# Causal mask partly carried inside the score product of a split-precision attention

### What is the reference?

```python
def _L0_attn_ref(x, Wq, Wk, Wv, Wo, bo):
    q = (x @ Wq.T).reshape(b, n, H, HD).transpose(0, 2, 1, 3)   # H = 16, HD = 8
    ...
    q = _rope(q)
    k = _rope(k)
    i = jnp.arange(n)                                           # n = 256
    add_mask = jnp.where(i[:, None] >= i[None, :], 0.0, NEG).astype(x.dtype)   # NEG = -10000
    scores = jnp.einsum('bhqd,bhkd->bhqk', q, k) * SCALE + add_mask
    attn = jax.nn.softmax(scores, axis=-1)
    out = jnp.einsum('bhqk,bhkd->bhqd', attn, v)
    out = out.transpose(0, 2, 1, 3).reshape(b, n, H * HD)
    return out @ Wo.T + bo
```

### What was edited?

For a causal layer the low-by-low place no longer holds the low parts. In q it holds 1 for queries of the first tile (below 128) and 0 for the others; in k it holds 0 for keys of the first tile and -10000/8 for the others. Over 8 channels this adds -10000 where the query lies in the first tile and the key in the second. These constants are loaded once, by eight transfers at the start, into the spread tiles; the second spread read of a causal block then writes 32 partitions in place of 64. The mask products that are left are four of 128 columns a round, where there were two of 256 and two of 128. The small weights are now issued behind these constants. The product of the low parts is no longer part of the first attention's scores.

```diff
--- before.py
+++ after.py
@@ -49,14 +49,15 @@
     turn = np.zeros((P, P))
     turn[p ^ 1, p] = np.where(p % 2 == 0, -1.0, 1.0)
     c["turn"] = turn
+
+    c["early"] = np.tile(np.arange(N) < P, (P, 1))
+    c["late"] = np.tile(np.where(np.arange(N) < P, 0.0, -10000.0 / HD8), (P, 1))
     for layer, (cos, sin) in enumerate((rope_tables()[0:2], rope_tables()[2:4])):
         c[f"cosk{layer}"], c[f"sink{layer}"] = cos, sin
         c[f"cosq{layer}"], c[f"sinq{layer}"] = cos * QK_SCALE[layer], sin * QK_SCALE[layer]
     c["ones"] = np.ones((P, P))
     c["before"] = p[:, None] < p[None, :]
-    k = np.arange(N)
-    c["future0"] = np.where(k[None, :] > p[:, None], -25.0, 0.0)
-    c["future1"] = np.where(p[None, :] > p[:, None], -25.0, 0.0)
+    c["future"] = np.where(p[None, :] > p[:, None], -25.0, 0.0)
     own = np.zeros((P, TB, 8))
     for t in range(TB):
         own[p, t, (t * P + p) // 32] = 1.0
@@ -351,10 +352,11 @@
                                    ks[b % 2][rows, h // 4, :], start=(t == 0 or not causal), stop=not causal,
                                    skip_group_check=causal)
             if causal:
+
                 for e in range(2):
-                    pe.matmul(S(p, e)[:, 0:N], c.mask400, c.future0, start=False, stop=True, skip_group_check=True)
-                    mm = pe.matmul(S(p, e)[:, N + P:2 * N], c.mask400, c.future1, start=False, stop=True,
-                                   skip_group_check=True)
+                    for t in range(TB):
+                        mm = pe.matmul(S(p, e)[:, t * (N + P):t * (N + P) + P], c.mask400, c.future, start=False, stop=True,
+                                       skip_group_check=True)
             mm.then_inc(scored.sem, 1)
 
         def turn(p, e):
@@ -589,6 +591,8 @@
             pool.tensor_tensor(lo, rot[:, :], hi.bitcast(F32), ALU.subtract).then_inc(parted.sem, 1)
 
         def lay(b, j):
+            if b == 0:
+                pool.wait_ge(*table_in)
             pool.wait_ge(*landed[j](32 * (b + 1) - 1))
             if b >= 2:
                 pool.wait_ge(*scored((b - 1) * PB - 1))
@@ -616,6 +620,7 @@
     def sp_program():
 
 
+
         wide = GQ * N
         for b in range(NB8):
             if b == B:
@@ -632,7 +637,10 @@
                 if b:
                     sp.wait_ge(*laid(2 * (b - 1) + j))
                 for n in range(2):
-                    if j == 0:
+                    if n and layer(b)[3]:
+                        src = bass.AP(tensor=box, offset=wide * (1 - j), ap=[[2 * wide, ROW], [1, wide]])
+                        dst = bass.AP(tensor=spreads[j], offset=wide, ap=[[4 * wide, ROW], [1, wide]])
+                    elif j == 0:
                         src = bass.AP(tensor=box, offset=n * wide, ap=[[2 * wide, ROW], [0, 2], [1, wide]])
                         dst = bass.AP(tensor=spreads[j], offset=n * wide, ap=[[2 * wide, 2 * ROW], [1, wide]])
                     else:
@@ -2922,10 +2930,9 @@
         w1, w2 = shared[:, 0:4, :], shared[:, 4:8, :]
         pairs += [(w1, a["L1_ffn_W1"].rearrange("(t p) d -> p t d", p=P)), (w2, a["L1_ffn_W2"].rearrange("p (t d) -> p t d", d=D))]
         late = where["sel"][0]
-        table_in = c.load("table", (table[:, 0:late - skip], const[:, skip:late]))
-        small_in = c.load("small", *pairs)
-        mask400, future0, future1 = eb("mask400", [P, P], BF16), eb("fut0", [P, N], BF16), eb("fut1", [P, P], BF16)
-        c.mask400, c.future0, c.future1 = mask400[:, :], future0[:, :], future1[:, :]
+        small = pairs
+        mask400, future = eb("mask400", [P, P], BF16), eb("future", [P, P], BF16)
+        c.mask400, c.future = mask400[:, :], future[:, :]
 
         w2l, pairs = {}, []
         for k in ("L2_attn_Wq", "L2_attn_Wk", "L2_attn_Wv", "L2_attn_Wo", "L2_ffn_Ws1", "L2_ffn_Ws3", "L2_ffn_Ws2"):
@@ -2944,11 +2951,16 @@
                   (w3e[:, :, :], a["L2_ffn_W3"].rearrange("e d h -> d e h")),
                   (w2e[:, :, :], a["L2_ffn_W2"].rearrange("(q e) h d -> (e h) q d", e=2))]
         pairs.append((table[:, late - skip:width - skip], const[:, late:width]))
+        eights = ExitStack()
+        t8 = Tiles8(nc, lambda k, s, dt=F32: eights.enter_context(nc.sbuf_tensor(f"sb_{k}", s, dt)))
+        wide = GQ8 * N
+        last_places = [(bass.AP(tensor=t8.spread[j], offset=3 * wide + g * N, ap=[[4 * wide, ROW8], [1, N]]),
+                        c.const(k)[0, :].partition_broadcast(ROW8)) for j, k in enumerate(("early", "late")) for g in range(GQ8)]
+        table_in = c.load("table", (table[:, 0:late - skip], const[:, skip:late]), *last_places)
+        small_in = c.load("small", *small)
         for eng in (pe, act, dve, pool):
             eng.wait_ge(*kept_in)
 
-        eights = ExitStack()
-        t8 = Tiles8(nc, lambda k, s, dt=F32: eights.enter_context(nc.sbuf_tensor(f"sb_{k}", s, dt)))
         w1s = {k: wsq[f"L1_attn_W{k}"][:, :] for k in "qkv"} | {"o": wsq["L1_attn_W0"][:, :]}
         with ExitStack() as first:
             xb = lambda k, s, dt=F32: first.enter_context(nc.sbuf_tensor(f"opening_{k}", s, dt))
@@ -2957,8 +2969,7 @@
 
             def make_masks():
                 dve.tensor_scalar(mask400[:, :], c.ident, 400.0, None, ALU.mult)
-                dve.tensor_copy(future0[:, :], tab("future0"))
-                dve.tensor_copy(future1[:, :], tab("future1")).then_inc(masks.sem, 1)
+                dve.tensor_copy(future[:, :], tab("future")).then_inc(masks.sem, 1)
 
             opening = Opening(c, xb, t8, x, xnT, x_in, weights_in, small_in, {k: wsq[f"L0_attn_W{k}"][:, :] for k in "qkvo"}, w1s,
                               {"q": bq[:, 0:1], "k": bk[:, 0:1]},
```

### What does the profiler show before the change?

The page is one execution under the profiler, slowest core; times in us unless marked ns, Lnnn a source line. Parts: engine busy times, 40 slices in busy tenths (PEclk is TensorE's granted clock), DMA queues, the critical chain, the costliest instruction groups (busy, mean ns, idle before and its releaser), DMA issues.

```text
span 3340.0 us, 74516 instructions
## 1 busy us (share of the span) xinstructions
PE 3139.0 (94%) x25141; PEld 2386.4 (71%) x25141; DVE 2572.4 (77%) x5708; ACT 2426.8 (73%) x7208; POOL 1981.2 (59%) x1915
## 2 busy tenths in 40 slices
PE   6999999998699988999989999999999999999997
PEld 5777777766588868788777777776777777676675
DVE  7888999976877776366467887787787788778776
ACT  6888898874355547536448888888888888888885
POOL 3423322322255544525328888888888888888884
PEclk8999999999799999999989999999999999999999
DMA  4222322200000010200100000000000000000000
GB/s 122 74 75 71 127 85 81 81 20 7 1 1 1 1 47 2 70 13 20 42 14 2 1 2 2 2 1 2 2 1 2 2 2 1 2 2 1 2 2 26
DMA packets 67782, 84.51 MB, mean 25 GB/s; under 512 B 7568, under 2 KB 57552, under 8 KB 67152
## 3 DMA queue, kind: packets, MB, share of 16 engines
q1 hardware_dynamic: 66112, 79.34, 7.6%
q10 hardware_dynamic: 1296, 0.41, 0.1%
HBM read 60.85 MB, written 18.87 MB: 24 GB/s over the span
## 4 chain that ended last, share of the span: by engine, by line
PE 45%; POOL 6%; ACT 5%; DVE 4%; issue 3%; DVEq 0%; POOLq 0%; ACTq 0%
PE psum L2444 8%; PE psum L2459 8%; PE psum L2434 8%; PE psum L2482 5%; POOL attn_p L2827 4%; ACT attn_p L2557 3%; PE psum L2389 2%; POOL attn_qf L2821 2%; PE psum L1838 2%; PE psum L1696 2%; PE psum L1929 2%; PE psum L1698 2%; PE psum L1697 1%; DVE sb_few L2686 1%; PE psum L1740 1%
## 5 line engine op out<-in xcount | busy, mean ns | idle before, releaser
L2557 ACT ACTIVATE attn_p<-psum,sb_few 128x256 f32<-128x256 f32 x1536 | 709.7, 478 | 250.8 <-DVE sb_few L2686 246.6
L2827 POOL TENSOR_TENSOR attn_p<-attn_p,sb_few 128x512 f32<-128x512 f32 x768 | 782.4, 1039 | 135.0 <-DVE sb_few L2693 135.0
L2686 DVE TENSOR_REDUCE sb_few<-psum 128x2 f32<-128x512 f32 x768 | 491.5, 681 | 19.8 <-PE psum L2434 19.8
L2459 PE MATMUL psum<-attn_pt,attn_v 128*64 128x256 f32 x3072 | 416.3, 391 | 32.1 <-DVE attn_ql L2705 27.7
L2444 PEld LDWEIGHTS psum<-sb_kept,attn_p 128*128 128x128 f32 x3072 | 328.8, 141 | 163.5 <-issue 92.3
L2444 PE MATMUL psum<-sb_kept,attn_p 128*128 128x128 f32 x3072 | 426.9, 280 | 7.6 <-POOL attn_p L2827 7.5
L535 ACT ACTIVATE sb_a_p<-psum,sb_a_nm 128x256 f32<-128x256 f32 x1024 | 407.4, 499 | 10.4 <-DVE sb_a_nm L462 10.4
L462 DVE TENSOR_REDUCE sb_a_nm<-psum 128x2 f32<-128x512 f32 x512 | 328.8, 684 | 49.8 <-PE psum L356 36.9
L2459 PEld LDWEIGHTS psum<-attn_pt,attn_v 128*64 128x64 f32 x3072 | 192.8, 136 | 179.9 <-issue 57.6
L2557 ACT ACTIVATION_READ_ACCUMULATOR attn_p<-psum,sb_few 128x1 f32 x1536 | 319.6, 208 | 0.0
L2699 DVE COPY attn_pt<-psum 128x512 f32<-128x512 f32 x384 | 262.6, 684 | 70.0 <-PE psum L2444 67.6
(11 more groups left out here) (438 smaller groups left out, 8182.3 us busy)
## 6 DMA issues: line engine op xcount, KB each, us to landing
sb_a_spread<-a_spilled SPq DMA_DIRECT2D x128, 256.0 KB, 3.1
a_spilled<-sb_a_part_hi SPq DMA_DIRECT2D x64, 128.0 KB
a_spilled<-sb_a_part_lo SPq DMA_DIRECT2D x64, 128.0 KB
sb_gate_up<-in_L_ffn_Wg SPq DMA_DIRECT2D x32, 128.0 KB
sb_gate_up<-in_L_ffn_Wu SPq DMA_DIRECT2D x32, 128.0 KB
sb_down_w<-in_L_ffn_Wd SPq DMA_DIRECT2D x32, 128.0 KB, 2.5
sb_x<-in_L_attn_x SPq DMA_DIRECT2D x4, 512.0 KB, 7.4
out<-sb_x SPq DMA_DIRECT2D x4, 512.0 KB, 3.3
```

Source lines behind the costliest of these rows:

```text
L2459: mm = pe.matmul(O[half(e), :], V[u % 2][:, kt, h * HD3:(h + 1) * HD3], PTs[p % 2][:, e, kt, :], start=(kt == 0), stop=(kt == TB - 1))
L2557: ins = act.activation(Pr[p % 3][:, e, t, :], S(p, e)[:, t * N:(t + 1) * N], ACT.Exp, bias=nm[:, p % 4, e, t:t + 1], accum_out=rsum[:, p % ...
L2686: dve.tensor_reduce(nm[:, p % 4, e, :], S(p, e).rearrange("p (t n) -> p t n", t=TB), AX.X, ALU.max, negate=True).then_inc(maxed.sem, 1)
L2827: pool.tensor_tensor(P3, P3, spread(rinv[:, p % 4, e, :], N), ALU.mult).then_inc(normed.sem, 1)
```

### How long did it take before?

| | |
|---|---|
| median of three | 3337.28 us (3337.1 to 3339.46) |
| profiled execution | 3341.29 us, span 3340.0 us |
| granted TensorE clock, mean | 0.979 of full speed |
| PE busy | 3139.0 us (94%) |
| DVE busy | 2572.4 us (77%) |
| ACT busy | 2426.8 us (73%) |
| POOL busy | 1981.2 us (59%) |

### What was expected?

The prediction took TensorE to bound the first attention: 14 us saved on its mask products, less a fifth for VectorE, leaves about 11.5 us, with nothing from transfers or constants. It forecast 3326 us, 3322 to 3331 in 8 of 10 cases.

### What happened to the run time?

About level: a run takes 0.22% less time than it did.

The changed kernel took 3329.61 us (median of 8 runs, 3327.25 to 3333.28) against 3337.19 us before (8 runs, 3335.11 to 3340.63): ratio 0.9978, 95% interval 0.9969 to 0.9987, which is 4 to 10 us. On the chip of the first experiments it was 3330.05 against 3339.86 us, ratio 0.9975 (0.9966 to 0.9984). The profiled spans are 3330.0 and 3340.0 us.

A forecast was written before the change was run, and what follows sets the result against it.

The forecast's parts named there:

- TensorE sets the pace: First attention: TensorE is busy all the time, VectorE 44.5 and ScalarE 42.6 of 50 us.
- two of a round's four mask products become 0.055 us shorter: First attention: 128 columns instead of 256 take 0.06 instead of about 0.115 us, saving 0.11 us a round.
- 14 us saved on TensorE over 128 rounds: First attention: 0.11 us a round, over 16 sequences of 8 rounds, saves 14 us.
- VectorE would take back a fifth: First attention: VectorE, 93% busy in shorter rounds, holds TensorE back in rounds with its extra work; about 11.5 us remain.
- two neighbouring rounds (2.61 us each): First attention: mask products starting at 199.87 and, two rounds later, 205.09 us gave about 2.61 us a round.
- The smaller transfers are worth nothing: Spread writes: the second one of each operand halves, but this is off the path and transfers have room.
- the opening hides the constants: Opening: eight constant rows at some 0.43 us each delay small weights about 3.5 us, hidden before the table's read at 26.3.
- 11.5 us forecast: First attention: what remains of the 14 us saved on TensorE after a fifth is taken off for VectorE.
- The way to a slower kernel: VectorE takes all saved time and late small weights hold up the opening 3.5 us: 3341 us; slower by over 0.2%: 0.04.

The follow-up runs named there:

- the first experiments: On one chip: changed kernel again, narrower products alone, constants and smaller writes alone, changed kernel with two ScalarE copies earlier; 3330.05, 3330.12, 3340.95, 3320.43 us against 3339.86 before.

### Why was the prediction right, and which step of it was wrong?

- **TensorE sets the pace, and two of a round's four mask products become 0.055 us shorter: right.** From the first mask product to what follows it was 0.35 us before and 0.24 us after. Six of the eight rounds of a block became 0.10 to 0.11 us shorter. This is the main cause of the measured outcome: with the narrower products alone, without the constants that mask the keys of the second tile and with the spread writes of before, the kernel took 3330.12 us, the changed one 3330.05 us and the one before 3339.86 us on the same chip.
- **14 us saved on TensorE over 128 rounds: right in size, if nothing stands in its way.** With two copies of ScalarE moved earlier in both kernels, so that TensorE no longer waits for them, narrowing the products took the causal attention from 346.8 to 333.4 us, 13.4 us, with all eight rounds shorter.
- **VectorE would take back a fifth, in rounds that carry its extra work: wrong, the engine and the mechanism.** The causal attention, first to last mask product, fell from 348.9 to 338.4 us: 10.5 of 14 us arrived and a quarter was missing. It was missing in two rounds of eight, which kept their 3.67 and 3.25 us. They end on a copy that ScalarE does in its program order behind the exponentials of the round before; TensorE's weight load waits for it and comes 3.01 us after the turns of the round before, with wide and with narrow products. With these two copies put ahead of the second head's exponentials, and VectorE's and TensorE's instructions unchanged, the two rounds fell to 3.50 and 3.09 us, the causal attention from 338.5 to 333.2 us and the kernel from 3330.05 to 3320.43 us, while VectorE was busy 92% of the time. So its load was not what held them; the trace shows TensorE waiting for VectorE in one round of 128 only, for 0.18 us.
- **The slip behind it.** The forecast took an engine's busy share as the measure of how much it can hold back. ScalarE was the less busy of the two (42.6 against 44.5 of 50 us) and yet ended two rounds, because of where its copy stood. The trace before showed it: round 2 took 3.61 us there in block 2, where the copy of the tokens does not run yet, and 3.67 us in every block that has it, and its weight load started 0.05 us behind the end of the copy. It was ended by the copy already and could give nothing. The kernel before with the two copies moved confirms it for both rounds: they fell by 0.05 to 0.06 us, to 3.61 and 3.20 us. The forecast also took two neighbouring rounds (2.61 us each) for the mean, which is 22.02/8 = 2.75 us; the sum over 128 rounds did not hang on it.
- **The smaller transfers are worth nothing, and the opening hides the constants: right.** The constants and halved writes alone gave a ratio of 1.0003 (0.9994 to 1.0013). An issue of a constant row took 0.63 us, not 0.43, and the small weights came 5.08 us later, but the table's first reader started at 26.48 us, against 26.32, and still waited for TensorE.
- **The time.** 3326 us was forecast, 3329.61 us measured, inside 3322 to 3331. The traces differ by 10.0 us in span, close to the 11.5 us forecast; the medians by 7.6 us. That the span came so close is partly luck: the fifth was a guess at VectorE's share, and the quarter that did go missing went to ScalarE's copies. The 2.4 us between span and medians are within the scatter of single executions (up to 7 us). On another chip such differences went with the mean granted clock: the kernel before took 3341.25 us in median at 0.979 and at most 3338.61 us at 0.981 or more, and the changed kernel was never above 0.979. Why some executions are granted more stays open. The way to a slower kernel, late small weights and a gain swallowed by VectorE, did not come about.

### What carries over to other kernels?

Before you multiply a saving by the number of rounds, lay the rounds of one period side by side and ask of each what ends it: a round that already ends on another engine's copy gives nothing, however full the engine that you shorten looks. Where engines run their programs in order, a short copy that feeds the critical engine belongs ahead of long work that nobody waits for yet; here that move was worth as much again as the change (3330.05 to 3320.43 us), and it let the change pay nearly in full, 13.4 of 14 us.

### What did the runs show of the hardware that was not expected?

- TensorE's busy time hid the wait completely. In the causal attention of the changed kernel the view by stretch has it busy all the time while it waited in two rounds a block:

```profile
60.00:390.00 330.00, 330.00 (x3397) 247.10 (x3399) 300.00 (x726) 287.45 (x764) 117.97 (x152) 1.00 0.24 78
```

 The waits of the same stage name neither of ScalarE's two copies; they do in the second attention, where the gaps are longer. Waits of the changed kernel between 420 and 640 us (engine and line, what was waited for, us in total, times, longest; L334 is the product with Wo, L557 the copy of the turned output):

```profile
PEld psum L334 <- ACT sb_a_oT L557: 2.9, 11, 0.3
```

 The Trainium skill, "Perfetto Trace Analysis", section Identifying the Most-Contended Engine, says that matmul busy time is a poor measure of how near the limit a kernel runs, since matmuls are pipelined. This trace agrees: the changed kernel, busy 330.00 of 330 us, was slower (3330.05 us) than the same kernel with the two copies moved, busy 329.82 us (3320.43 us).
- A wait of 0.05 us cost about twice that here. In the changed kernel's round 2 the late copy delayed the products' start by some 0.05 us (0.93 us behind the turns in place of 0.88), and the weight load, no longer hidden behind the turns, stretched the projection by another 0.05 us or so (314.04 to 314.58 us, 0.54 us, against 0.44 with the copy early, 310.61 to 311.05).
- Moving the two copies in the changed kernel made the second attention 4.6 us shorter as well, where only the copy of the turned output recurs in every block: the round that takes this output through Wo took 3.25 to 3.39 us and then 2.90 to 3.15 us. The kernel before gained 5.7 us in median from the move alone (3336.19 to 3330.50 us).
